# Perceiver layer on one core: order of loads and key copies, first maxima later, query rounding on ScalarE, more spare products

**Profile.** How to read it: one execution, slowest core, us unless ns; L and a number is a source line. 1 busy time by engine, 2 the same in 40 slices (tenths; PEclk the granted TensorE clock), 3 DMA queues, 4 the chain that set the end, 5 groups by cost and what they waited for, 6 DMA issues and landing times.

```text
span 289.3 us, 6406 instructions
## 1 busy us (share of the span) xinstructions
PE 250.6 (87%) x2313; PEld 190.0 (66%) x2313; DVE 171.3 (59%) x488; ACT 158.7 (55%) x311; POOL 130.4 (45%) x134
## 2 busy tenths in 40 slices
PE   6697396977799889999999978899778999999984
PEld 3576384756578658899888767668566844555652
DVE  1746868475867888889885225586554638222102
ACT  2055579596979679999999991112001313333211
POOL 2107568494969438778897880370011310000000
PEclk9799889799999999999999999999999999999999
DMA  6833475548571179936080535992000003176601
GB/s 143 202 91 109 130 184 143 154 116 176 139 191 36 37 216 363 382 107 205 18 293 3 183 129 162 386 407 83 0 2 1 0 0 78 71 273 224 223 9 36
DMA packets 35062, 41.28 MB, mean 143 GB/s; under 512 B 2904, under 2 KB 31320, under 8 KB 34904
## 3 DMA queue, kind: packets, MB, share of 16 engines
q1 hardware_dynamic: 34168, 40.26, 45.7%
q10 hardware_dynamic: 868, 0.66, 1.0%
HBM read 38.53 MB, written 0.26 MB: 134 GB/s over the span
## 4 chain that ended last, share of the span: by engine, by line
PE 50%; DVE 16%; ACT 13%; issue 7%; DMA 6%; SPq 3%; POOL 3%; DVEq 0%; ACTq 0%; POOLq 0%
PE banks L1305 8%; PE banks L1312 7%; PE banks L1737 6%; PE banks L1698 5%; ACT S L682 4%; DMA S<-in_ctxT_dram 4%; PE banks L1513 3%; PE banks L1410 3%; PE banks L1487 3%; PE banks L1488 3%; PE banks L1319 3%; ACT R L624 2%; ACT banks L690 2%; DVE S L932 2%; PE banks L1516 2%
## 5 line engine op out<-in xcount | busy, mean ns | idle before, releaser
L523 POOL TENSOR_TENSOR S<-S 128x768 f16<-128x768 f32 (+1 forms) x34 | 54.8, 1614 | 15.0 <-ACT S L686 15.0
L1312 PE MATMUL banks<-S 64*128 64x256 f32 x384 | 47.9, 397 | 7.8 <-DMA S<-in_ctxT_dram 7.4
L932 DVE TENSOR_REDUCE S<-banks 128x2 f32<-128x512 f32 (+1 forms) x68 | 46.0, 684 | 3.1 <-PE banks L1410 1.6
L1312 PEld LDWEIGHTS banks<-S 64*128 64x128 f32 x384 | 37.5, 194 | 15.4 <-DMA S<-in_ctxT_dram 8.0
L682 ACT ACTIVATE S<-banks 128x1024 f16<-128x1024 f32 x34 | 35.3, 1038 | 3.7 <-PE banks L1488 3.2
L1487 PE MATMUL banks<-S,R 66*128 66x256 f16 x136 | 32.0, 272 | 2.4 <-DVE S L1033 1.5
L1488 PE MATMUL banks<-S,R 128*128 128x256 f16 x136 | 32.1, 273 | 0.0
L479 POOL TENSOR_TENSOR S<-S 128x256 f16<-128x256 f32 x32 | 20.8, 671 | 20.5 <-ACT S L608 20.2
L1513 PE MATMUL banks<-R,S 128*128 128x129 f16 x272 | 28.2, 220 | 1.5 <-POOL S L523 1.0
L1305 PE MATMUL banks<-S 128*128 128x256 f32 (+3 forms) x112 | 25.6, 374 | 4.0 <-DVE S L1078 1.8
L686 ACT ACTIVATE S<-banks 128x768 f32<-128x768 f32 (+1 forms) x34 | 27.4, 807 | 0.0
(11 more groups left out here) (217 smaller groups left out, 468.8 us busy)
## 6 DMA issues: line engine op xcount, KB each, us to landing
R<-in_wo_dram SPq DMA_DIRECT2D x11, 1024.0 KB, 5.9
S<-in_ctxT_dram SPq DMA_DIRECT2D x32, 192.0 KB, 3.6
R<-in_wi_dram SPq DMA_DIRECT2D x6, 1024.0 KB, 12.3
wi_res<-in_wi_dram SPq DMA_DIRECT2D x5, 1024.0 KB, 11.0
S<-in_ctx_dram SPq DMA_DIRECT2D x16, 192.0 KB, 2.6
R<-R SPq DMA_DIRECT2D x16, 128.0 KB, 2.5
rowv<-in_rows_dram SPq DMA_DIRECT2D x1, 1280.5 KB, 7.4
S<-in_gates_dram SPq DMA_DIRECT2D x1, 768.0 KB, 7.4
```

Source lines behind the costliest of these rows:

```text
L523: pool.tensor_tensor(p_lo[:, k % PV_RING, 0:n], prob[:, k % PROB_RING, 0:n], p_hi[:, k % PV_RING, 0:n], ALU.subtract).then_inc(sem("plo0_d ...
L932: dve.tensor_reduce(pmax[:, :, bass.ds(i, 1)], v(bank[banks + s], "p (a k) -> p a k", a=2), AX.X, ALU.max).then_inc(sem("max_done"), 1)
L1312: ins = pe.matmul(dst[l], stationary[half, k], moving[half, k], start=k == 0, stop=k == NCK - 1)
```

**Timings so far.**

| what | value |
|---|---|
| time, median of 3 runs | 292.73 us (291.43 to 294.69) |
| profiled execution: its time, its span | 291.12 us, 289.3 us |
| busy share of the span: PE, DVE, ACT, POOL | 87%, 59%, 55%, 45% |
| chain that ended last: DMA `S<-in_ctxT_dram` (transposed context) | 4% of the span |
| 20 to 28 us: PE, DVE, ACT, POOL busy | 6.35, 5.12, 4.81, 4.74 us of 8 |
| 28 to 36 us: PE, DVE, ACT, POOL busy | 3.40, 7.18, 3.93, 4.78 us of 8 |
| 68 to 76 us: PE, DVE, ACT, POOL busy; DMA share | 7.84, 5.12, 5.81, 4.39 us of 8; 0.55 |
| 76 to 84 us: the same | 6.03, 5.46, 6.25, 6.82 us of 8; 0.77 |
| first product after the spare ones (L1305) | starts at 9.43 us, TensorE idle for 2.85 us before it |

**Task.**

```python
x = x + xattn(ctx, layernorm(x), mask, ...)
# in it, for the 4096 context rows and the 256 latent rows:
kv   = concat(layernorm(ctx) @ Wkv.T, lat @ Wlkv.T)
k, v = kv[..., :256], kv[..., 256:]          # 4 heads of 64
qn   = rmsnorm(lat @ Wq.T, qn_g) * 64 ** -0.5
kn   = rmsnorm(k, kn_g)
attn = softmax(where(mask, qn @ kn.T, -big))
out  = (attn @ v) @ Wo.T + bo
```

**Modification.** Six edits. SyncE asks for the context of group g + 2 ahead of the key copy of an older group, where the copy came first. The first maxima of a group, and their scores, come five steps behind it, where it was four, with one more of them behind the last step. The queries are rounded to f16, twice side by side, by ScalarE in step 2, and the rest is taken by GpSimd in step 3; VectorE's split is gone, and so is the separate `q_max` tile with its eight transposes. The turn and store of the queries come after step 4, where it was 3; the two constant rows of the turned queries are set once by VectorE at the start. ScalarE's table of square roots is loaded before three of its DMA issues. TensorE runs 44 spare products at the start, where it ran 20.

```diff
@@ -205,7 +205,6 @@
         take, _ = region(wi_res[:].rearrange("p e k n -> p (e k n)"))
         wc_raw = v(take(NCK * C), "p (k n) -> p k n", k=NCK)
         lat = two(take(H2 * C))
-        q_max = v(take(H2 * HEADS * KR, F16), "p (a h d) -> p a h d", a=H2, h=HEADS)
         q_hh = v(take(H2 * HEADS * P, F16), "p (a h d) -> p a h d", a=H2, h=HEADS)
         qf = take(512)
         qn = take(512)
@@ -380,9 +379,9 @@
             sp.dma_start(wq, v(wqT, "(k p) n -> p k n", k=2)).then_inc(sem("latent_weights_in"), 16)
             load_ctx(1, 1)
             for g in range(4):
+                reload(g, g % 2)
                 if g == 3:
                     copy_high(0)
-                reload(g, g % 2)
                 if g == 1:
 
                     sp.dma_start(keyA[DH:DH + 1], key_ones).then_inc(sem("keyA_in"), 16)
@@ -393,8 +392,8 @@
                     sp.dma_start(wl, v(wlkvT, "(k p) n -> p k n", k=2)).then_inc(sem("latent_weights_in"), 16)
             with sp.Fori(2, NCP // 2 - 1) as it:
                 for s in range(2):
+                    reload(2 * it + s, s)
                     copy_high(2 * it + s - 3)
-                    reload(2 * it + s, s)
             for g in range(NCP - 5, NCP - 1):
                 copy_high(g)
             sp.wait_ge(sem("keyB_done"), 16 * NPAIR)
@@ -446,8 +445,6 @@
             pool.memset(small[:, 140:172], RMS_EPS / RANGE)
             pool.memset(ones[:], 1.0)
             pool.memset(ones16[:], 1.0)
-            pool.memset(q_max[:, :, :, DH:DH + 1], -BIG * VALID)
-            pool.memset(q_max[:, :, :, DH + 1:KR], BIG)
             pool.memset(q_exp[:, :, :, DH + 1:KR], BIG)
             pool.memset(mask16, VALID)
             pool.memset(val16[:, :, :, V1:V1 + 1], 1.0).then_inc(sem("pool_consts"), 1)
@@ -504,6 +501,10 @@
                     scale_keys(1, 1)
                 else:
                     pool_step(g, g % 2)
+                if g == 3:
+                    pool.wait_ge(sem("q_split"), 1)
+                    pool.tensor_tensor(q_exp[:, :, :, 0:DH], v(qn, "p (a h d) -> p a h d", a=H2, h=HEADS),
+                                       q_hh[:, :, :, 0:DH], ALU.subtract).then_inc(sem("q_split"), 1)
             with pool.Fori(0, 4) as it:
                 for k in range(2):
                     pool_step(2 * it + 7 + k, (7 + k) % 2)
@@ -563,10 +564,10 @@
             act.dma_start(colc[:, 2], cols_ctx[32:, 1:4].unsqueeze(0).to_broadcast([2, CK, 3])
                           ).then_inc(sem("wc_in"), 16)
             act.dma_start(xbuf[:], v(x[0], "(h p) c -> p h c", p=P)).then_inc(sem("x_in"), 16)
+            nc.scalar.preload_act_table(ACT.Sqrt)
             act.dma_start(cst[:, 0:C_TRI], consts[:, 0:C_TRI]).then_inc(sem("ident_in"), 16)
             act.dma_start(rowv[:, 0:early], rows[0:early].partition_broadcast(P)).then_inc(sem("rows0_in"), 16)
             act.dma_start(mask8, v(mask, "o (p n) -> (o p) n", n=P)).then_inc(sem("mask_in"), 16)
-            nc.scalar.preload_act_table(ACT.Sqrt)
             act.wait_ge(sem("ident_in"), 16)
             act.activation(id16[:], ident, ACT.Copy).then_inc(sem("id16_done"), 1)
 
@@ -656,6 +657,11 @@
                     act.activation(qsq, bank[4], ACT.Square).then_inc(sem("q_sq"), 1)
                     act.wait_ge(sem("q_ss"), 1)
                     act.activation(qsd, qss, ACT.Sqrt, scale=1.0 / DH).then_inc(sem("q_sd"), 1)
+                if g == 2:
+                    act.wait_ge(sem("qn_ready"), 1)
+                    act.activation(v(q_hh, "p a h (c d) -> p (a h) c d", c=2),
+                                   heads8(qn).unsqueeze(2).to_broadcast([P, 2 * HEADS, 2, DH]), ACT.Copy
+                                   ).then_inc(sem("q_split"), 1)
             with act.Fori(0, 4) as it:
                 for k in range(2):
                     act_step(2 * it + 7 + k, (7 + k) % 2)
@@ -816,6 +822,8 @@
 
 
 
+            link(dve.memset(qT_max[DH:KR], BIG))
+            dve.memset(qT_max[DH:DH + 1], -BIG * VALID)
             link(dve.memset(cmean, 0.0))
             for half in lane:
                 ins = dve.memset(cmean[half, half], 1.0 / DC)
@@ -859,18 +867,9 @@
                 link(dve.reciprocal(qr, qsd))
                 dve.tensor_tensor(heads8(qf), heads8(bank[4]), per_head(qr), ALU.mult).then_inc(sem("q_scaled"), 1)
 
-            def q_split():
-                dve.wait_ge(sem("qn_ready"), 1)
-                exact = v(qn, "p (a h d) -> p a h d", a=H2, h=HEADS)
-                link(dve.tensor_copy(q_max[:, :, :, 0:DH], exact))
-                for a in range(2):
-                    dve.tensor_copy(v(q_hh[:, a], "p h (c d) -> p h c d", c=2),
-                                    q_max[:, a, :, 0:DH].unsqueeze(2).to_broadcast([P, HEADS, 2, DH]))
-                link(dve.tensor_tensor(q_exp[:, :, :, 0:DH], exact, q_max[:, :, :, 0:DH], ALU.subtract), "q_split")
-
             def q_store():
                 dve.wait_ge(sem("qT_mm"), 1)
-                link(dve.tensor_copy(v(qT_max[0:KR], "p h t -> p (h t)"), bank[6].bitcast(F16)[0:KR, :]))
+                link(dve.tensor_copy(v(qT_max[0:DH], "p h t -> p (h t)"), bank[7].bitcast(F16)[0:DH, :]))
                 link(dve.tensor_copy(v(qT_hh, "p h t -> p (h t)"), bank[7].bitcast(F16)), "qT_ready")
 
 
@@ -944,10 +943,8 @@
                 sum_squares(g, s)
                 if has(g + 1, NCP):
                     ctx_aggr(g + 1, 1 - s)
-                if isinstance(g, int) and g == 5:
-                    group_max(0, 0, 6, 0)
-                if has(g - 4, NPAIR) and not (isinstance(g, int) and g == 4):
-                    group_max(g - 4, g - 4, 6, s)
+                if has(g - 5, NPAIR):
+                    group_max(g - 5, g - 5, 6, 1 - s)
                 if has(g + 1, NCP):
                     ctx_rstd(g + 1, 1 - s)
                 key_scale(g, s)
@@ -963,9 +960,7 @@
                 dve_step(g, g % 2)
                 if g == 0:
                     q_norms()
-                if g == 1:
-                    q_split()
-                if g == 3:
+                if g == 4:
                     q_store()
             with dve.Fori(0, 4) as it:
                 for k in range(2):
@@ -995,6 +990,7 @@
                 group_max(g, g, 6, g % 2)
 
             last = NPAIR - 1
+            first_max(last - 5)
             latent_keys(last, 0)
             sum_squares(last, 0)
             first_max(last - 4)
@@ -1335,7 +1331,7 @@
 
 
             pe.wait_ge(sem("pool_consts"), 1)
-            for _ in range(20):
+            for _ in range(44):
                 pe.matmul(bank[0][:, 0:2 * P], ones16[:], ones[:].bitcast(F16), start=True, stop=True)
             pe.wait_ge(sem("wg_done"), 1)
             product(bank[7][:, 0:C], [cmean] * NCK, [wc[:, k] for k in range(NCK)]).then_inc(sem("cmean_mm"), 1)
@@ -1356,11 +1352,10 @@
                 pe.wait_ge(sem("q_split"), 1)
                 pe.wait_ge(sem("bw_done"), 1)
                 pe.wait_ge(sem("id16_done"), 1)
-                for src, dst, n in ((q_max, bank[6], KR), (q_hh, bank[7], P)):
-                    for h in range(HEADS):
-                        for a in range(2):
-                            ins = pe.transpose(dst.bitcast(F16)[0:n, h * T + a * P:h * T + (a + 1) * P],
-                                               src[:, a, h, :], id16[:])
+                for h in range(HEADS):
+                    for a in range(2):
+                        ins = pe.transpose(bank[7].bitcast(F16)[:, h * T + a * P:h * T + (a + 1) * P],
+                                           q_hh[:, a, h, :], id16[:])
                 ins.then_inc(sem("qT_mm"), 1)
 
 
@@ -1438,10 +1433,8 @@
                     keys_values(g, s)
                 if has(g - 2, NPAIR):
                     turn_keys(g - 2, s)
-                if isinstance(g, int) and g == 5:
-                    first_scores(0, 0)
-                if has(g - 4, NPAIR) and not (isinstance(g, int) and g == 4):
-                    first_scores(g - 4, s)
+                if has(g - 5, NPAIR):
+                    first_scores(g - 5, 1 - s)
 
             pe.wait_ge(sem("wprep_done"), 1)
             for g in range(7):
@@ -1450,13 +1443,14 @@
                     latent_queries()
                 else:
                     pe_step(g, g % 2)
-                if g == 3:
+                if g == 4:
                     turn_q()
             with pe.Fori(0, 4) as it:
                 for k in range(2):
                     pe_step(2 * it + 7 + k, (7 + k) % 2)
             pe_step(NCP - 1, 1)
             last = NPAIR - 1
+            first_scores(last - 5, 1)
             latent_keys_values(last, 0)
             pe.wait_ge(sem("kraw"), NCP)
             turn_keys(last - 2, 0)
@@ -1520,6 +1514,8 @@
             def turn_queries(h):
 
                 pe.wait_ge(sem("shift_done"), h + 1)
+                if h == 0:
+                    pe.wait_ge(sem("q_split"), 2)
                 if h >= 2:
                     pe.wait_ge(sem("o_done"), 2 * (h - 1))
```

**Outcome.** Change in run time: -4.0%.

| | time, us | ratio to the kernel before, 95% interval |
|---|---|---|
| before | 292.08 (290.19 to 294.69) | |
| changed | 279.83 (279.05 to 280.93) | 0.9604 (0.9538 to 0.967) |
| compared again with the last experiments, on one chip: before | 289.11 (286.37 to 292.64) | |
| the same: changed | 279.23 (278.11 to 280.78) | 0.9669 (0.9607 to 0.9732) |

The ratios leave out runs that took over 1.5% longer than the fastest of the same kernel, so they differ a little from the quotients of the medians (without these runs the medians are 11.6 and 9.5 us apart).

A forecast was written before the change was run, and what follows sets the result against it. TensorE's products of the 16 groups were taken to set the pace in the first 103 us. Gains of 4 + 5 + 0.5 - 0.5, counted as 9 to 10 us, led to 283 us, range 278.5 to 288.5.

The forecast's parts named there:

- The query split: Before group 4: taking the split out of VectorE's order ends waits of VectorE (4.6 us) and TensorE (4.59); gain 4 us.
- The loads: Groups 4 to 15: context loads asked for ahead of key copies, 4.1 us a group from 4.54; gain about 5 us.
- The later maxima: Behind the last group: one more score and one more maximum, a cost under 1 us.
- The start: Kernel start: 24 more spare products fit 2.85 us idle only if the clock rises; gain 0 to 1 us.
- The prediction's worst case: Kernel start: spare products stay at 0.22 us each and end at 11.9 us, 2.4 us late.
- The side that did not come: Slower ending, 296 us: late spare products, longer loads and copies eating both gains, later query turn 1 us; slower chance 0.06.

The follow-up runs named there:

- the last experiments: Changed kernel with key copy ahead of load, query split on VectorE and 20 spare products: 289.24 us; beside it the changed kernel as is: 279.23 us.

**Why the prediction held, and where it was mis-sized.**

The prediction was 283 us within 278.5 to 288.5; the time is 279.83 us, by the medians a gain of 12.25 us where 9 to 10 were counted (the terms add up to 9). Compared again on one chip, the gain was 289.11 - 279.23 = 9.9 us. The main cause is two waits of TensorE in the stage of the context groups that the change cut down: the wait for context loads that stood behind key copies (7.4 us in the kernel before, 1.9 in the changed one), and the wait for keys that stood behind the query split (4.59 and 1.16 us). In the changed kernel with the copy ahead of the load again, and nothing else, the time was 285.07 us; with the split back on VectorE alone, 283.95 us. Both were timed on a chip where the kernel before took 290.12 us and the changed one was not timed. With both back and 20 spare products it took 289.24 us, against 289.11 for the kernel before and 279.23 for the changed one on the same chip.

**The query split, counted as 4 us.** VectorE waited for GpSimd's gain and split the queries itself before it took up the keys of group 2, and all that follows on ScalarE, GpSimd and TensorE came later. By the first pair of traces 3.73 us were gained between the products of group 1 and of group 5; with the split put back alone, group 4 starts 3.75 us later. ScalarE and GpSimd took 1.04 and 1.16 us for it, as counted, where they had room.

**The loads, counted as 5 us: 4.1 us a group, where it was 4.54.** The mechanism held: a load stood on SyncE behind a copy that waited for ScalarE's store. In the kernel with the copy ahead, the context of group 6 was asked for 3.4 us later than in the changed kernel although its buffer came free at the same time, and the waits for loads were 7.8 us, against 1.9. The Trainium skill, "DMA: Bandwidth & Descriptors", section "Anatomy of one DMA — SWDGE (gpsimd) path", says of the DMA engines that "any semaphore wait happens on the issuing sequencer before dispatch"; the trace agrees for SyncE, where 2.55 of these 3.4 us had gone by when it was past the copy and asked for the group's untransposed rows. The rest is a longer issue of that request (1.27 us against 0.40). The size of 4.1 us was close in the stretch that was counted, from group 4 to 15: 4.06 us, 5.3 us in all. But the turn of the queries moved into this stretch, behind the products of group 4; from group 5 to 15 a group costs 3.94 us (4.64 before), 6.93 us in all. The count left out the clock: after 1.82 us of waiting the kernel before was granted 0.72 over 6 us, and one group's products took 4.55 us in place of 2.86. That is 1.69 us which went with the wait.

**How the gain divides between the two.** One pair of traces does not fix it. With the copy, the split and 20 spare products put back, the kernel lost 4.95 us between group 1 and group 5 against the changed one on the same chip, and the lower clock fell there, on the products of group 4 (4.87 us). From group 5 to 15 it lost only 2.9 us, with 1.00 granted there, where the first pair had 6.93 us with one fall. So the three parts put back are shown to make up the gain, and each of the two waits to be worth some us by itself. The counted shares of 4 and 5 us lie within about 2 us of either pair, and that the 9.9 us of the second comparison lie in the counted 9 to 10 is in part luck.

**The later maxima, counted as a cost under 1 us.** This step missed what they are for. The cost is small: from group 15 to the first scores of the rest of attention it takes 16.50 us, where it took 16.32 before and 15.93 in the changed kernel with the maxima four behind. But with the loads ahead the copies come later, and with the maxima four behind the kernel took 281.77 us, with 3.7 us of waits of TensorE for key copies. So the later maxima keep the new order from costing about 2 us.

**The start, counted as 0 to 1 us.** Group 1 was 1.56 us earlier. The spare products are 0.9 us of it: in the changed kernel with 20 of them group 1 started at 18.70 us in place of 17.80, and the granted clock between 10 and 14 us was 0.65 in place of 1.00. (Over all traces group 1 starts at 17.36 to 17.96 us with 44, in five, and at 18.69 and 18.70 with 20, in two.) By the times alone, 280.25 us against 279.83, this gain is not shown. The prediction's worst case, that all 44 run at 0.22 us, did not come: they took 7.68 us, so the clock rose among them. The Trainium skill, "TensorE: Matmul & The Clock Gate", section "What's actually happening", says that the engine starts throttled and activity releases it; the trace agrees, with 20 products in 4.45 us in the kernel before and 44 in 7.68. The other 0.66 us was not tried alone and stays open. VectorE scaled the weights from 7.88 us in place of 8.50, where it had waited 0.42 us for a small load; the table load and the constants moved there together.

**The side that did not come.** The way to 296 us was that loads and copies, closer together, each take longer, and that the later turn of the queries adds 1 us. The first did not show: from request to landing the median of the transposed context stayed at 3.6 us and that of the key copies at 2.5, and the loads were late only twice. The turn, halved, took 0.61 us where it took 1.91.

The 12.0 us between the spans of the two profiled executions are more than the 9.9 us of the second comparison, and the kernel before varies: its 13 runs in the second comparison lie between 286.37 and 292.64 us, with mean granted clocks from 0.969 to 0.994, and the profiled one, of the first, took 291.12. The changed kernel's four runs there lie between 278.11 and 280.78 us, at 0.991 to 1.000. That fewer waits leave the clock fewer occasions to fall would fit these figures; it was not tried.

**What to carry to other kernels.**

On an engine that issues transfers in program order, put first the request whose condition is met first, and the copy that waits for a long chain behind it; then look who reads the copy and give that reader the slack that the copy lost (here one group more, worth about 2 us). A small job in the order of a busy engine costs its wait as well as its work: the split was 3.2 us of VectorE behind 1.39 us of waiting, and cost TensorE 3.7 us. Count a wait of TensorE with the lower clock that can follow it: 1.69 us for a wait of 1.82 here. And do not read the worth of each part from one pair of traces: the stretch of the loads was worth 6.9 us in one pair here and 2.9 in another.

**What the hardware showed that was not expected.**

The same wait does not always cost the clock. In five traces of kernels that are alike up to there, with 44 spare products, TensorE was idle for 1.91 to 1.92 us ahead of the first turn of keys; the 24 products of group 3 after it took 2.86 us in three of them and 4.55 us in two, with 1.00 and 0.69 granted between 25.5 and 31 us. One of each, the changed kernel and the one with the maxima four behind:

```profile
25.17 0.62 PE L1397 MATMUL banks<-id,S 128*128 128x128 f16 x8 [1.92 <-POOL S L476]
25.72 2.86 PE L1308 MATMUL banks<-S 64*128 64x256 f32 x24
```

```profile
24.72 0.62 PE L1398 MATMUL banks<-id,S 128*128 128x128 f16 x8 [1.92 <-POOL S L476]
25.27 4.55 PE L1309 MATMUL banks<-S 64*128 64x256 f32 x24
```

The two are those whose 44 spare products had been the quickest at the start, 6.55 and 6.93 us against 7.19 to 7.88; five traces are too few to say more. In the kernel before, an idle time of 1.82 us was followed by 4.55 us, and one of 3.14 us by 2.86 us at 1.00. So the length of one idle time alone does not tell whether the clock falls.

At the very start the granted clock reads 1.00 between 2 and 6 us, yet the spare products took 0.22 us each (20 in 4.45 us); the same shape later took 0.12 us (16 in 1.91 us). The reading of the first microseconds is not to be trusted against the durations.
